# A selective-scan stage on one Trainium2 core: every fourth product with B moved to GpSimd, the row scatters put at the scan's end, and a new order of steps

## Chip, cores and metric

The kernel runs on one core of one Trainium2 chip. The metric is the device time of one execution in microseconds (us). Five engines work side by side, each through its own instructions in order: TensorE (PE, with PEld its weight loads), VectorE (DVE), ScalarE (ACT), GpSimd (POOL) and SyncE (SP, which here only issues transfers). They wait for one another on semaphores.

## What is computed

Four layers over x[8, 512, 256], each added to its input after a layer norm. The first is a Mamba block, and its scan is what the change touches:

```python
dt = softplus(dt @ dt_proj_w + dt_proj_b)          # [B, L, 512]
A = -exp(A_log)                                    # [512, 16]
dA = exp(dt[..., None] * A)                        # "decay"
dBu = (dt * u)[..., None] * Bm[:, :, None, :]      # "drive": the product with B
s_t = dA_t * s_{t-1} + dBu_t                       # the scan over L = 512 steps
y_t = sum_n s_t * C_t                              # product with C, sum over 16 states
y = (y + u * D_param) * silu(gate);  out = y @ out_proj_w
```

After it come causal attention with a gated MLP of 1024, a gated linear attention over chunks of 64 (GLA), and a mixture of 32 experts of which each token takes 4.

## The kernel before

The batch has 8 sequences. A sequence has two parts: its scan part (the Mamba block) and its rest part (attention, MLP, GLA and the expert routing's input). The kernel is a software pipeline: the scan part of sequence 0 alone, then seven turns in each of which the rest of sequence t is interleaved with the scan of sequence t+1, then the rest of sequence 7. Turn 0 stands by itself, turns 1 to 6 are one loop body. Then all experts run over rows that the routing has scattered to DRAM, and a last stage sums four expert rows per token.

On every engine both parts are generators that yield between steps. `weave` (L106) interleaves them by a table of numbers, `ORDER` (L55): so many steps of the rest, so many of the scan, and so on. Each engine has its own row of numbers; `LAST` (L71) does this for the last rest. The order on an engine is thus fixed when the program is built.

The scan of a sequence is cut in 32 units (`unit_of`, L99): a unit is one tile of 128 channels and two of the 16 states, as 128 x 1024 numbers. Units 0 to 15 alternate between channel tiles 0 and 1, units 16 to 31 between 2 and 3. Each unit passes through:

- decay on ACT (L970, two exponentials), two buffers;
- drive on DVE (L1239): `dtu` times a row pair of B that was broadcast from DRAM to all partitions, four buffers (`NDRIVE`);
- the scan instruction on DVE (L1207), in place on the drive buffer;
- the product with C on DVE (L1216), in the same buffer;
- the sum over states on PE (L1738, products with the identity into one PSUM bank).

DVE issues them as scan u, drive u+1, product u. The next drive of a buffer waits until PE has summed the unit that lay in it (`unit_summed`). The B and C rows are loaded by SP (L576), two units to a load and two slots; a load waits until the drives, or the products, of the load before last in its slot are done.

Ahead of the units stand, in the scan part: the norm of the three projections, whose sums of squares DVE forms (L1178, `a_ss`) and whose scale POOL computes (L764 to L767, `a_rr`); DVE multiplies with it (L1184). Then PE transposes and projects, ACT and POOL form softplus (L775 to L783 on POOL, four instructions for each of four channel tiles, all 128 x 512), and DVE forms `dtu` = dt * u (L1191).

Routing of the sequence whose rest ended a turn earlier also lies in the scan part ("late"). DVE ends it with L1327 (`routed`), and POOL then issues 16 indirect transfers (L750, `late_part`), which scatter the rows of `stage` to DRAM. In POOL's program these 16 stand between `a_off` and the scale `a_rr`. The rest of a sequence ends with a norm that ACT writes into `stage` (L1099), after the scatters of the sequence before have landed.

In the rest part the names used below are: the attention's score units with their row maxima on DVE (L1380, 22 of them) and four additions after them (L1389), exponentials on ACT (L1017), the MLP's eight tiles (DVE L1418), the end of the MLP (L1352), and in GLA the running sum (L1431), the scaled queries (L1440), the states (L1454, L1459), sums of squares (L1471, `g_ss`), their scale on POOL (L731 and L733, `g_rr`), its use on DVE (L1478, L1480), and at the turn's end the addition of the Mamba block's output to x (L1227).

Of the kernel before, what the change touches and what calls it, by code (L numbers as in the profile page):

```python
# [18 lines left out]
ALU = mybir.AluOpType  # L19
# [4 lines left out]
P = 128  # L24
# [31 lines left out]
    "SP": [0, 1, 4, 10, 1, 1, 2, 1, 1, 1, 1, 6, 1],  # L56
    "POOL": [1, 1, 1, 27, 7],
    "ACT": [2, 2, 4, 1, 1, 1, 1, 7, 1, 1, 1, 7, 1, 3, 1, 1, 2, 2, 2, 1, 1, 9, 9, 1, 7, 1, 3, 1, 1, 1, 4, 1, 4,
        2, 3, 1, 7, 1, 2, 1, 2, 1, 1, 1, 2, 1, 1, 1, 1, 1, 1, 1, 2, 1, 1, 1, 2, 1, 2, 1, 1, 1, 6, 1, 2, 1, 1, 1,
        4, 4, 1, 1, 6, 1, 2, 1, 4],  # L60
    "DVE": [2, 1, 1, 9, 1, 5, 34, 1, 6, 1, 9, 11, 1, 15, 1, 1, 3, 2, 3, 4, 2, 1, 1, 2, 1, 2, 1, 3, 1, 2, 4, 2,
# [10 lines left out]
    "POOL": [0, 1, 2, 12, 1, 1, 2, 3, 4],  # L72
    "ACT": [0, 2, 1, 2, 98],
    "DVE": [0, 1, 2, 3, 1, 3, 2, 1, 118],
# [20 lines left out]
NU = NPAIR * NCT  # L95
LAG = 1


def unit_of(u):  # L99


    tile = u // (2 * NPAIR) * 2 + u % 2
    return u // 2, u % (2 * NPAIR) // 2, tile

# [146 lines left out]
def build(nc, counted, x, w, wt, mod_b, wo, g_gk2, g_norm, out):  # L251


    with ExitStack() as ctx:
# [229 lines left out]
        drive_ready = Signal(sem("drive_ready"), NU)  # L484
# [61 lines left out]
        def _(sp):  # L546
# [9 lines left out]
            def scan_in(turn):  # L556
# [11 lines left out]
                for load in range(2 * NPAIR):  # L568
                    yield
                    pair, slot = load % NPAIR, load % 2  # L570
                    for g, used in enumerate((drive_ready, unit_done)):


                        if load >= 2 or not isinstance(turn, int) or turn:
                            sp.wait_ge(used.sem, used.at(turn, 2 * max(0, load - 1)))
                        sp.dma_start(bc[:, slot, g], rows[g, 2 * pair:2 * pair + 2, :].partition_broadcast(P)).then_inc(bc_in[g][slot].sem, 16)  # L576
# [84 lines left out]
        def _(pool):  # L661
# [79 lines left out]
            def late_part(late):  # L741


                for j in range(TOPK * NT):
                    yield
                    if late is not None:
                        if j == 0:
                            pool.wait_ge(lv.sem, lv.named(late, "routed"))
                            apart(pool)
# [3 lines left out]
            def scan_part(turn, late):  # L753
# [6 lines left out]
                yield from late_part(late)  # L760
# [1272 lines left out]
```

## Time and profile before

| quantity | value |
|---|---|
| device time, median of 3 runs | 3230.65 us (3229.12 to 3234.72) |
| device time of the profiled execution | 3229.89 us |
| its span, first to last instruction | 3228.1 us |
| PE busy | 2572.7 us (80%) |
| DVE busy | 2166.8 us (67%) |
| ACT busy | 1342.2 us (42%) |
| POOL busy | 768.5 us (24%) |
| mean granted TensorE clock | 0.883 of 2.4 GHz |
| scan of sequence 0 alone, up to its last addition | 248.5 us |
| turn 0 (no routing in it) | 333.7 us |
| turns 1 to 6 | 328.6 to 331.4 us each |
| last rest | 286.3 us |
| experts, then sums | 312.5 and 63.1 us |

The shares are means over stages with different limits: the scan of sequence 0 alone, the turns, the last rest and the experts. Busy time of an engine tells what it did; what a stage is worth is read from the waits in it, that is, the idle time before an instruction and the engine named as its releaser.

### The profile page before, as it was taken

Reading aid. Unit: us, or ns where it says so; the run is one execution under the profiler, and the core shown is the slowest. Engines: PE = TensorE matmul, PEld = TensorE weight load, DVE = VectorE, ACT = ScalarE, POOL = GpSimd, SP = SyncE. Lnnn points to the kernel's source line nnn. Section 1 sums busy time; section 2 is a strip of 40 time slices with the busy share of each in tenths; the row PEclk is TensorE's granted clock in tenths of the full one; section 3 lists DMA queues with packets and bytes.
Section 4 is the critical chain, followed back from the end, with each engine's and each line's share of the span. In section 5 each row is a group of like instructions: output and inputs, shape, how many; then the busy total and the mean of one; then the engine's idle time right before and its main releaser. Section 6 shows DMA issues by size and latency. Waiting matters only on the chain. (4 is left out here: it accounts for less than half of the span.)

```text
span 3228.1 us, 37378 instructions
## 1 busy us (share of the span) xinstructions
PE 2572.7 (80%) x11114; PEld 1331.0 (41%) x11114; DVE 2166.8 (67%) x2950; ACT 1342.2 (42%) x2116; POOL 768.5 (24%) x725
## 2 busy tenths in 40 slices
PE   4558897889688977897799779976997798639990
PEld 2114343534353434443444344444434433337770
DVE  1994778587757885787578767876687830236566
ACT  3223555354435543554346524652465212313330
POOL 3200301240115011501150115011411110235554
PEclk8678898999889988998899889998999869769995
DMA  2220221122102310231123211221122320055558
GB/s 96 98 99 7 79 97 59 40 88 103 59 31 86 109 66 29 74 114 67 35 68 105 71 48 61 100 75 55 55 89 87 114 54 20 12 155 162 165 158 325
DMA packets 119730, 275.58 MB, mean 85 GB/s; under 512 B 14272, under 2 KB 62800, under 8 KB 119392
## 3 DMA queue, kind: packets, MB, share of 16 engines
q1 hardware_dynamic: 103392, 232.23, 21.3%
q0 software_dynamic: 13824, 38.55, 3.4%
q10 hardware_dynamic: 2304, 2.20, 0.2%
q8 instruction: 107, 1.75, 0.2%
q14 instruction: 103, 0.84, 0.1%
HBM read 220.95 MB, written 51.98 MB: 85 GB/s over the span
## 5 line engine op out<-in xcount | busy, mean ns | idle before, releaser
L1738 PE MATMUL bank<-scan,ident 128*128 128x512 f32 x1024 | 564.2, 682 | 113.3 <-DVE scan L1216 72.8
L1207 DVE TENSOR_TENSOR_SCAN scan<-scan 128x1024 f32<-128x1024 f32 x256 | 600.8, 2347 | 69.4 <-ACT scan L970 63.3
L970 ACT ACTIVATE scan<-scan,resident 128x511 f32<-128x511 f32 x512 | 338.9, 712 | 371.2 <-DVE scan L1207 365.8
L1738 PEld LDWEIGHTS bank<-scan,ident 128*128 128x128 f32 x1024 | 203.4, 213 | 367.9 <-issue 227.1
L1216 DVE TENSOR_TENSOR scan<-scan 128x1024 f32<-128x1024 f32 x256 | 328.6, 1284 | 35.0 <-PE bank L1643 29.5
L1239 DVE TENSOR_TENSOR scan<-scan 128x1024 f32<-128x1024 f32 x256 | 324.3, 1267 | 40.9 <-PE bank L1738 35.7
L731 POOL TENSOR_SCALAR rs<-mv 128x4 f32<-128x4 f32 x24 | 10.3, 428 | 1247.4 <-DVE off L1151 1247.4
L1380 DVE TENSOR_REDUCE rest<-bank 128x2 f32<-128x1024 f32 (+3 forms) x176 | 197.3, 1128 | 104.7 <-PE bank L1797 101.9
L1643 PE MATMUL bank<-hT,wslot 128*128 128x512 f32 x512 | 248.6, 608 | 10.4 <-DVE rest L1407 7.8
L1017 ACT ACTIVATE rest<-bank 128x2048 f32<-128x2048 f32 (+3 forms) x128 | 157.9, 1234 | 180.9 <-PE bank L1817 180.9
L1792 PE MATMUL bank<-rest 32*128 32x384 f32 (+3 forms) x1024 | 208.2, 511 | 3.6 <-DVE rest L1380 2.5
L750 POOL DMA_INDIRECT rows_dram<-stage,slot_at x128 | 125.5, 981 | 310.8 <-DVE chosen L1327 267.2
L1643 PE MATMUL bank<-xT,resident 128*128 128x512 f32 (+1 forms) x352 | 178.9, 648 | 17.1 <-ACT hT L990 13.4
L875 ACT ACTIVATE scan<-bank 128x512 f32<-128x512 f32 x112 | 65.3, 595 | 303.0 <-PE bank L1632 198.8
L1632 PE MATMUL bank<-ident,rest 128*128 128x128 f32 x352 | 68.7, 364 | 148.5 <-DVE rest L1445 76.9
L840 POOL DMA_INDIRECT y_dram<-rest,y_at x160 | 153.4, 959 | 123.5 <-DVE rest L1578 121.0
L1643 PE MATMUL bank<-scan,resident 128*128 128x512 f32 x320 | 150.8, 612 | 6.0 <-ACT scan L875 2.7
L1643 PEld LDWEIGHTS bank<-hT,wslot 128*128 128x128 f32 x512 | 91.0, 190 | 147.9 <-issue 142.8
L1947 PE MATMUL bank<-scan,rest 128*128 x640 | 144.1, 348 | 0.0
L1632 PEld LDWEIGHTS bank<-ident,rest 128*128 128x128 f32 x352 | 57.2, 190 | 164.1 <-issue 118.0
L1108 ACT ACTIVATE rest<-bank 128x256 f32<-128x256 f32 x160 | 61.3, 383 | 150.0 <-PE bank L1938 150.0
L1756 PE MATMUL bank<-wslot,rest 128*128 128x256 f32 x512 | 121.5, 381 | 1.8 <-PE bank L1738 1.7
(270 smaller groups left out, 4163.9 us busy)
## 6 DMA issues: line engine op xcount, KB each, us to landing
scan<-bc_dram SPq DMA_DIRECT2D x256, 512.0 KB, 3.7
wslot<-wt SPq DMA_DIRECT2D x64, 384.0 KB, 3.5
rest<-rows_dram SPq DMA_DIRECT2D x160, 134.0 KB, 2.2
scan<-y_dram SPq DMA_DIRECT2D x32, 512.0 KB, 9.8
scan<-wt SPq DMA_DIRECT2D x4, 1536.0 KB, 9.9
resident<-w SPq DMA_DIRECT2D x1, 4528.5 KB, 13.2
xa<-x SPq DMA_DIRECT2D x8, 512.0 KB, 3.7
x_dram<-xb SPq DMA_DIRECT2D x8, 512.0 KB, 3.5
```

The source lines that it names most:

```text
L840: g.indirect_dma_start(y_dram, bass.IndirectOffsetOnAxis(ap=y_at[:, b % (2 * NYS):b % (2 * NYS) + 1], axis=0), ys[:, b % NYS], None).then_ ...
L970: i = a.activation(decay[:, unit % 2, n, 1:], dt[:, c, 1:], ACT.Exp, scale=a_neg[:, c, 2 * pair + n:2 * pair + n + 1])
L1017: a.activation(probT[:, u % NPT, :, 0:SEQ - j * P], banks(("ST", u))[:, :, 0:SEQ - j * P], ACT.Exp)\
L1207: d.tensor_tensor_scan(flat, decay[:, unit % 2].rearrange("p n t -> p (n t)"), flat, 0.0, ALU.mult, ALU.add).then_inc(decay_used.sem, 1)
L1216: d.tensor_tensor(drive[:, unit % NDRIVE], drive[:, unit % NDRIVE], bc[:, load % 2, 1], ALU.mult).then_inc(unit_done.sem, 1)
L1239: d.tensor_tensor(drive[:, unit % NDRIVE], dtu[:, c].unsqueeze(1).broadcast_to([P, 2, SEQ]), bc[:, load % 2, 0], ALU.mult).then_inc(drive_ ...
L1380: d.tensor_reduce(nmax[:, t, heads, r].rearrange("p i r -> p r i"), banks(("S", u))[:, :, 0:n * width].rearrange("p r (i k) -> p r i k", i=n),
L1632: m = t_.transpose(b[0:src.shape[1], cols], src, ident[0:src.shape[0], 0:src.shape[0]])
L1643: m = t_.matmul(b[0:rows, cols], lhsT, rhs, start=(i == 0), stop=(i == len(pairs) - 1))
L1738: m = t_.matmul(A.bank(("y", c)), ident[:, :], drive[:, unit % NDRIVE, n], start=(pair == 0 and n == 0), stop=(pair == NPAIR - 1 and n == 1))
L1792: t_.matmul(b[:, k, at:at + width], qT[rows, i, t * P:(t + 1) * P], kT[rows, i, 0:width], start=(i == heads.start), stop=False, skip_group ...
L1947: m = t_.matmul(bank[2 + b % 2][:, 0:2 * EI].rearrange("p (g i) -> p g i", g=2), xTb[:, b % 2, c * P:(c + 1) * P], weights, start=(c == 0) ...
```

## The change

Three things change. Of the 32 drives of a sequence, those of units 3, 7, 11, ... 31 (`POOL_DRIVES`, eight) are computed by POOL and counted in a semaphore of their own, `pool_drive`; DVE's scan of such a unit waits on that, and SP's loads of B wait on both semaphores. In POOL's scan part the scatters are taken from ahead of the scale and put behind everything: scale, softplus, eight drives, then 16 scatters, each of which also waits until a given number of scans is done (one for the first, 31 for the last). `ORDER` and `LAST` hold new numbers. Nothing is added to or taken from the arithmetic.

```diff
 ORDER = {
-    "POOL": [1, 1, 1, 27, 7],
+    "POOL": [0, 1, 2, 16, 1, 1, 2, 1, 1, 12, 1, 5, 2],
...
+POOL_DRIVES = range(3, NU, 4)
...
+def drives(by_pool, before):
+    return sum(1 for u in range(before) if (u in POOL_DRIVES) == by_pool)
...
-        drive_ready = Signal(sem("drive_ready"), NU)
+        drive_ready = Signal(sem("drive_ready"), drives(False, NU))
+        pool_drive = Signal(sem("pool_drive"), drives(True, NU))
...
+                        if (load >= 2 or not isinstance(turn, int) or turn) and g == 0:
+                            sp.wait_ge(drive_ready.sem, drive_ready.at(turn, drives(False, done)))
+                            apart(sp)
+                            if drives(True, done) or not isinstance(turn, int) or turn:
+                                sp.wait_ge(pool_drive.sem, pool_drive.at(turn, drives(True, done)))
+                        elif load >= 2 or not isinstance(turn, int) or turn:
+                            sp.wait_ge(unit_done.sem, unit_done.at(turn, done))
...
-            def late_part(late):
+            def late_part(late, turn=None):
...
+                        if turn is not None:
+                            pool.wait_ge(decay_used.sem, decay_used.at(turn, j * NU // (TOPK * NT) + 1))
+                            apart(pool)
                         g.indirect_dma_start(rows_dram, bass.IndirectOffsetOnAxis(ap=slot_at[:, j:j + 1], axis=0),
                                              stage[:, j % NT], None).then_inc(scattered.sem, 16)
...
                 marked("a_off", offsets(sp_, turn, a_off, a_rs, s))
-                yield from late_part(late)
                 yield
                 pool.wait_ge(sv.sem, sv.named(turn, "a_ss"))
...
+                for unit in POOL_DRIVES:
+                    yield
+                    load, _, c = unit_of(unit)
+                    pool.wait_ge(bc_in[0][load % 2].sem, bc_in[0][load % 2].at(turn, 16 * (load // 2 + 1)))
+                    apart(pool)
+                    pool.wait_ge(sv.sem, sv.named(turn, f"dtu{c}"))
+                    if unit >= NDRIVE:
+                        apart(pool)
+                        pool.wait_ge(unit_summed.sem, unit_summed.at(turn, unit - NDRIVE + 1))
+                    g.tensor_tensor(drive[:, unit % NDRIVE], dtu[:, c].unsqueeze(1).broadcast_to([P, 2, SEQ]), bc[:, load % 2, 0], ALU.mult).then_inc(pool_drive.sem, 1)
+                yield from late_part(late, turn)
...
-                    dve.wait_ge(drive_ready.sem, drive_ready.at(turn, unit + 1))
+                    made = pool_drive if unit in POOL_DRIVES else drive_ready
+                    dve.wait_ge(made.sem, made.at(turn, drives(unit in POOL_DRIVES, unit + 1)))
...
-                    if unit + 1 < NU:
+                    if unit + 1 < NU and unit + 1 not in POOL_DRIVES:
                         yield
                         drive_unit(turn, unit + 1)
```

POOL in the loop body, from the norm ahead of the scan to the first softplus instruction; before:

```order
L739 TENSOR_TENSOR a_off<-a_off,a_rs 128x4
L748 ISA
L750 DMA rows_dram<-stage,slot_at 135296x268 x16
L762 REGISTER_ALU
L764 TENSOR_SCALAR a_ss<-a_ss 128x4
L765 TENSOR_SCALAR a_ss<-a_ss 128x8
L766 REGISTER_ALU
L767 TENSOR_TENSOR a_ss<-a_ss,minus_half 128x12
L773 REGISTER_ALU
L775 TENSOR_SCALAR scan<-scan 128x512
```

The same place now:

```order
L753 TENSOR_TENSOR a_off<-a_off,a_rs 128x4
L778 REGISTER_ALU
L780 TENSOR_SCALAR a_ss<-a_ss 128x4
L781 TENSOR_SCALAR a_ss<-a_ss 128x8
L782 REGISTER_ALU
L783 TENSOR_TENSOR a_ss<-a_ss,minus_half 128x12
L789 REGISTER_ALU
L791 TENSOR_SCALAR scan<-scan 128x512
```

The 16 scatters no longer stand ahead of the scale.

POOL in the loop body, the end of a turn, from the GLA gate's product with its norm weight to the scale `g_rr`; before:

```order
L816 TENSOR_TENSOR rest<-rest 128x512
L818 ISA
L820 TENSOR_TENSOR rest<-rest,gnorm 128x256 x4
L823 REGISTER_ALU
L731 TENSOR_SCALAR g_ss<-g_ss 128x16
L732 REGISTER_ALU
L733 TENSOR_TENSOR g_ss<-g_ss,minus_half 128x16
```

The same place now, first the drive of unit 31 with the first scatter, then the eleventh scatter with the scale:

```order
L847 TENSOR_TENSOR rest<-rest,gnorm 128x256 x4
L803 REGISTER_ALU
L808 REGISTER_ALU
L809 TENSOR_TENSOR scan<-scan 128x1024
L762 ISA
L765 REGISTER_ALU
L767 DMA rows_dram<-stage,slot_at 135296x268
```

```order
L765 REGISTER_ALU
L767 DMA rows_dram<-stage,slot_at 135296x268
L850 REGISTER_ALU
L745 TENSOR_SCALAR g_ss<-g_ss 128x16
L746 REGISTER_ALU
L747 TENSOR_TENSOR g_ss<-g_ss,minus_half 128x16
```

Between the drive of unit 31 and the scale `g_rr` now lie eleven scatters; the other five follow the scale.

DVE at the same place, from the first sum of squares on to the gated output (turn 0, whose order is that of the loop body); before, where the scan is L1207, the drive L1239 and the product with C L1216:

```order
L1471 TENSOR_REDUCE g_ss<-hT 128x4
L1207 SCALAR_TENSOR_TENSOR scan<-scan 128x1024
L1471 TENSOR_REDUCE g_ss<-hT 128x4 x2
L1239 TENSOR_TENSOR scan<-scan 128x1024
L1471 TENSOR_REDUCE g_ss<-hT 128x4
L1216 TENSOR_TENSOR scan<-scan 128x1024
L1478 TENSOR_TENSOR n_all<-n_all,g_ss 128x256 x4
L1480 TENSOR_TENSOR n_all<-n_all,rest 128x1024
```

Now, where they are L1235, L1267 and L1244:

```order
L1235 SCALAR_TENSOR_TENSOR scan<-scan 128x1024
L1499 TENSOR_REDUCE g_ss<-hT 128x4 x2
L1244 TENSOR_TENSOR scan<-scan 128x1024
L1235 SCALAR_TENSOR_TENSOR scan<-scan 128x1024
L1499 TENSOR_REDUCE g_ss<-hT 128x4
L1506 TENSOR_TENSOR n_all<-n_all,g_ss 128x256
L1244 TENSOR_TENSOR scan<-scan 128x1024
L1506 TENSOR_TENSOR n_all<-n_all,g_ss 128x256 x2
L1235 SCALAR_TENSOR_TENSOR scan<-scan 128x1024
L1506 TENSOR_TENSOR n_all<-n_all,g_ss 128x256
L1508 TENSOR_TENSOR n_all<-n_all,rest 128x1024
```

Before, the scans around the last sum of squares are those of units 28 and 29; now they are 29, 30 and 31. Counted along DVE's whole turn, 23 scans stood ahead of the scaled queries (L1440) and 26 do now; at the first row that closes attention (L1395) it was 8 and is 10. PE has the sums of eight units between the first MLP tile and the last one's products before, and of six now.

## Rows read from the trace of the kernel before

**Rows 1.** Windows by turn: stretch, length, each engine's busy time and instructions.
```profile
core 0: us, PE busy (x) PEld busy (x) DVE busy (x) ACT busy (x) POOL busy (x), PEclk, DMA share, GB/s
0.00:248.50 248.50, 132.01 (x256) 55.22 (x256) 173.54 (x141) 71.97 (x112) 46.90 (x75) 0.77 0.26 95
248.50:582.20 333.70, 282.00 (x1181) 136.33 (x1182) 235.97 (x248) 155.97 (x223) 55.24 (x46) 0.90 0.19 64
910.80:1242.20 331.40, 279.70 (x1207) 138.93 (x1207) 244.16 (x285) 156.94 (x226) 71.37 (x64) 0.91 0.21 71
```

**Rows 2.** Windows by stage of turn 2, columns as in rows 1.
```profile
930.00:968.00 38.00, 37.87 (x153) 22.57 (x153) 20.45 (x54) 18.58 (x34) 1.55 (x2) 1.00 0.01 3
968.00:1003.00 35.00, 32.74 (x179) 13.95 (x178) 25.76 (x27) 10.30 (x16) 19.85 (x20) 0.99 0.37 123
1003.00:1056.00 53.00, 46.95 (x362) 19.36 (x361) 45.67 (x30) 36.23 (x44) 25.84 (x14) 0.88 0.20 70
1068.00:1135.00 67.00, 65.97 (x177) 32.30 (x178) 53.46 (x44) 36.81 (x43) 0.00 (x0) 1.00 0.30 101
1135.00:1167.00 32.00, 25.57 (x74) 13.24 (x72) 23.40 (x26) 19.98 (x29) 7.97 (x7) 0.89 0.18 64
```

**Rows 3.** Timeline of DVE, one undisturbed unit: start, length, instruction [idle before, releaser].
```profile
1035.22 2.28 DVE L1207 TENSOR_TENSOR_SCAN scan<-scan 128x1024 f32<-128x1024 f32 x1
1037.42 1.20 DVE L1239 TENSOR_TENSOR scan<-scan 128x1024 f32<-128x1024 f32 x1
1038.54 1.21 DVE L1216 TENSOR_TENSOR scan<-scan 128x1024 f32<-128x1024 f32 x1
1039.67 2.28 DVE L1207 TENSOR_TENSOR_SCAN scan<-scan 128x1024 f32<-128x1024 f32 x1
```

**Rows 4.** Timeline of DVE, from the sums of squares to the scan's start.
```profile
967.46 0.69 DVE L1178 TENSOR_REDUCE a_ss<-scan 128x4 f32<-128x512 f32 x1 [2.15 <-ACT scan L936]
...
1006.70 1.09 DVE L1191 TENSOR_TENSOR scan<-scan 128x512 f32<-128x512 f32 x1 [0.36 <-POOL scan L783]
1012.68 1.09 DVE L1191 TENSOR_TENSOR scan<-scan 128x512 f32<-128x512 f32 x1 [4.90 <-POOL scan L783]
...
1014.94 3.24 DVE L1207 TENSOR_TENSOR_SCAN scan<-scan 128x1024 f32<-128x1024 f32 x1
1018.11 2.22 DVE L1239 TENSOR_TENSOR scan<-scan 128x1024 f32<-128x1024 f32 x1
```

**Rows 5.** Two lines of the final sums, on DVE and POOL: durations in ns, min/median/max.
```profile
L1586 DVE TENSOR_TENSOR scan<-scan x8: 3243/3244/3245, 3169.6 to 3220.5; 128x1024 f32<-128x1024 f32 x8
L846 POOL TENSOR_TENSOR scan<-scan x8: 3369/3377/3378, 3168.4 to 3219.3; 128x1024 f32<-128x1024 f32 x8
```

**Rows 6.** Timeline of POOL: first and last of 16 scatters, then the scale.
```profile
966.15 1.11 POOL L750 DMA_INDIRECT rows_dram<-stage,slot_at  x1 [36.93 <-DVE chosen L1327]
...
985.26 0.96 POOL L750 DMA_INDIRECT rows_dram<-stage,slot_at  x1 [0.30 <-issue]
...
986.85 2.30 POOL L767 TENSOR_TENSOR a_ss<-a_ss,minus_half 128x12 f32<-128x12 f32 x1
```

**Rows 7.** Timeline of all engines in the last rest: scatters beside DVE.
```profile
2785.35 1.22 DVE L1431 TENSOR_TENSOR_SCAN rest<-chunk_starts,rest 128x512 f32<-128x512 f32 x1 [22.27 <-POOL rest L816]
2785.47 1.97 POOL L750 DMA_INDIRECT rows_dram<-stage,slot_at  x1 [0.16 <-issue]
...
2789.03 1.23 POOL L750 DMA_INDIRECT rows_dram<-stage,slot_at  x1 [0.30 <-issue]
```

**Rows 8.** Timelines of DVE (first and last row) and POOL in GLA, turn 2.
```profile
1173.29 0.69 DVE L1440 SCALAR_TENSOR_TENSOR rest<-rest 128x512 f32<-128x512 f32 x1 [3.50 <-ACT rest L1069]
...
1212.92 2.92 POOL L733 TENSOR_TENSOR g_ss<-g_ss,minus_half 128x16 f32<-128x16 f32 x1
...
1215.96 1.43 DVE L1478 TENSOR_TENSOR n_all<-n_all,g_ss 128x256 f32<-128x256 f32 x4 [3.20 <-POOL g_ss L733]
```

**Rows 9.** Groups by line, PE's sums over states: busy us, mean ns.
```profile
L1738 PE MATMUL bank<-scan,ident 128*128 128x512 f32 x1024 | 564.2, 682 | 113.3 <-DVE scan L1216 72.8 <-DVE scan L1344 36.3 <-DVE rest L1459 2.5
```

More of the change, by code:

```diff
@@ L55 @@
 ORDER = {
-    "SP": [0, 1, 4, 10, 1, 1, 2, 1, 1, 1, 1, 6, 1],
-    "POOL": [1, 1, 1, 27, 7],
[L58 to L61, printed above, removed]
[5 rows of a table removed]
+    "SP": [0, 1, 1, 3, 1, 7, 1, 1, 2, 1, 2, 1, 2, 6, 1],
+    "POOL": [0, 1, 2, 16, 1, 1, 2, 1, 1, 12, 1, 5, 2],
+    "ACT": [0, 1, 6, 1, 1, 1, 1, 3, 1, 2, 1, 2, 3, 3, 2, 3, 2, 20, 5, 1, 6, 2, 6, 1, 1, 1, 2, 1, 8, 1, 3, 1, 3,
+        1, 4, 1, 1, 1, 1, 1, 4, 1, 1, 1, 2, 2, 4, 2, 1, 1, 2, 1, 1, 1, 2, 1, 1, 1, 3, 1, 2, 1, 6, 1, 1, 1, 1, 1,
+        3, 1, 2, 1, 6],
+    "DVE": [2, 1, 1, 4, 1, 6, 1, 1, 1, 1, 5, 1, 1, 1, 4, 1, 21, 1, 8, 1, 7, 1, 1, 12, 1, 16, 2, 1, 1, 1, 1, 3,
[5 rows of a table added]
 }
 LAST = {
-    "POOL": [0, 1, 2, 12, 1, 1, 2, 3, 4],
-    "ACT": [0, 2, 1, 2, 98],
-    "DVE": [0, 1, 2, 3, 1, 3, 2, 1, 118],
+    "POOL": [0, 1, 2, 4, 1, 10, 4, 2, 2],
+    "ACT": [0, 2, 1, 1, 1, 1, 97],
+    "DVE": [1, 1, 1, 5, 1, 1, 1, 1, 119],
     "PE": [0, 3, 2, 1, 162],
@@ L570, in scan_in @@
                     pair, slot = load % NPAIR, load % 2
-                    for g, used in enumerate((drive_ready, unit_done)):
-                        if load >= 2 or not isinstance(turn, int) or turn:
-                            sp.wait_ge(used.sem, used.at(turn, 2 * max(0, load - 1)))
+                    done = 2 * max(0, load - 1)
+                    for g in range(2):
+                        if (load >= 2 or not isinstance(turn, int) or turn) and g == 0:
[5 more added lines that the diff above has]
+                            sp.wait_ge(unit_done.sem, unit_done.at(turn, done))
                         sp.dma_start(bc[:, slot, g], rows[g, 2 * pair:2 * pair + 2, :].partition_broadcast(P)).then_inc(bc_in[g][slot].sem, 16)
```

10 rows, old and new, of the table ORDER are left out of this document.

## The prediction

> **What bounds the kernel now.** I read the windows by turn first: turn 2 lasts 331.4 us, PE is busy for 279.7 of them and DVE for 244.2 [rows 1]. Neither fills the turn, so the windows by stage come next [rows 2]. From 930 to 1003 PE is the bound (37.87 of 38, then 32.74 of 35 us), and again in the MLP (65.97 of 67). In attention, 1003 to 1056, PE has 46.95 and DVE 45.67 of 53 us: both are near their limit, and the scan units set DVE's pace there. After 1135 PE thins out (25.57 of 32), and the turn's end hangs on GLA's chain through DVE, ACT and POOL with the scan units that are left. The timelines then give the prices. One undisturbed unit takes DVE 4.45 us (1035.22 to 1039.67), of which the drive takes 1.12, from its start to the product's [rows 3]. In the scan of sequence 0 alone (the first 248.5 us) DVE does little else than units, so that it is the bound there.
>
> Two things are late in a turn. The sums of squares are formed at 967.46 [rows 4], but POOL is then in its 16 scatters (966.15 to 986.22, 20.1 us, 1.26 each) and finishes the scale only at 989.15 [rows 6]. So softplus is late, and DVE waits for it twice, 4.90 us the second time, until the scan starts at 1014.94 [rows 4].
>
> The other thing to see is what DVE and POOL do to each other. In the final sums DVE's addition of 128x1024 takes 3.244 us beside POOL's of the same size [rows 5]; such an instruction alone takes 1.2 [rows 3]. That is 2.02 us lost to one POOL instruction. At the scan's start, beside softplus, the scan instruction takes 3.24 instead of 2.28 and the drive 2.22 instead of 1.20 [rows 3, 4]: about 1.0 for each POOL instruction of half that size. It works the other way too: a scatter takes 0.96 alone [rows 6], but 1.97 and 1.23 beside DVE instructions with two operands in SBUF [rows 7]. So the two engines exclude each other for such instructions.
>
> The Trainium skill ("SBUF — State Buffer", section "SBUF: two separate sides") says the same: a GpSimd instruction and a DVE instruction with two SBUF inputs take one port pair in turns, each for its whole length. By that rule a drive moved to POOL spares DVE nothing while DVE has such work waiting. The trace agrees, with the 3.244 us. By that rule a moved drive stands at +0.9 us (2.02 lost, 1.12 spared), as I take it below where DVE is full; without it at -1.12, and all 64 drives of the run would come out 64 x 2.02 = 129 us lower. "Perfetto Trace Analysis", section "Optimizing Scalar/DVE Operations", of the same skill concludes that moving work between these two might not help; the first rival below is that case.
>
> **The change part by part, for a turn of the loop.** I sum along the path in two stretches: from the turn's start (910.8) to GLA's scaled queries (1173.29 [rows 8], 262.5 us in), and from there to its end (68.9 us).
>
> First stretch. (a) Scale ahead of the scatters. Without them the scale would end 2.9 us after the sums of squares, at about 971.3 instead of 989.15, 17.8 earlier. The new order puts four of the 22 score units ahead of the routing; the scores' stretch has 32.74 us of PE for about 22 units [rows 2], 1.5 each, so 6 us of this are given back. That leaves about 12, but the scan is still behind the last of the four additions after the scores, which ends at 1006.3 (the first `dtu` starts after a wait of 0.36 at 1006.70 [rows 4]), and PE was too full there for that to come much earlier. The scan starts at about 1008 instead of 1014.94: **-7**. At worst it gains 0, at best 12. (b) Drives. Each of the eight takes 1.12 from DVE and costs it up to 2.02 by the lock; nothing if POOL runs in a gap. In attention DVE has hardly a gap (45.67 of 53), so I take the full price for units 3, 7 and 11: 3 x 0.9 = **+2.7** (bounds 3 x -1.12 to +2.7). In the MLP and up to the queries (units 15, 19, 23) DVE idles 13.5 of 67 and 8.6 of 32 us, which covers 3 x 0.9; taken at nothing, and +2.7 if that cover is used up by the units that the new order brings here. (c) Units moved forward. Two more units lie ahead of attention's end, where DVE sets the pace: 2 x 4.45 = **+8.9**. Their sums leave the MLP, where PE is the bound: a unit costs PE 564.2/256 = 2.2 us [rows 9], so **-4.4**. The third moved unit falls in the idle time just named. Sum of the stretch: -7 + 2.7 + 8.9 - 4.4 = **+0.2**.
>
> Second stretch. (d) Three units fewer, 26 instead of 23 scans being done: DVE has no gap here worth naming, so 3 x 4.45 = **-13.4**. (e) Units 27 and 31 by POOL: 2 x 0.9 = **+1.8** (from -2.2). (f) The new wait. The scale `g_rr` now stands on POOL behind the drive of unit 31 and eleven scatters. DVE waits for that scale with nothing in between but what stands behind it: the product of unit 30, the scan of unit 31, the gated output, and through it PE's last projections. Eleven scatters take 11 x 1.26 = 13.9 us alone. While they run, DVE has scans 28, 29 and 30 with two products and two drives, 3 x 2.20 + 2 x (1.13 + 1.12) = 11.1, and four short sums, some 12.4 us. Beside those a scatter takes about 0.64 more (mean of 1.01 and 0.27 [rows 6, 7]), 1.9, so six or seven are done by then, and 4.5 x 1.26 = 5.7 remain; with the product of unit 28 that hid 1.1 us of the 3.20 wait before [rows 8] and has none in its place now, **+7** (0 if the drive of unit 31 comes early, 13 if each scatter meets a scan). Sum: -13.4 + 1.8 + 7 = **-4.6**.
>
> A turn of the loop: +0.2 - 4.6 = -4.4; six turns **-26**. Turn 0 has no scatters, so (f) is 0, and its scan starts a little later after its scores, which gives one us more in (a): 0.2 - 1 - 11.6 = **-12**. The scan of sequence 0 alone: DVE is the bound and has only instructions of two operands, 8 x 0.9 = **+7** (from -9). The last rest has no drives; ten scatters (12.6 us) now stand on POOL ahead of GLA's softplus, but behind the norm from which ACT and PE must first make the gate, so I take nothing (0 to +12.6). Experts and sums are unchanged. SP's added wait holds loads of B behind drives that POOL has done well ahead of their use, also nothing; queued behind it are the MLP's weights, for which PE would wait.
>
> Sum: -26 - 12 + 7 = -31 against the profiled execution's 3229.89 us (span 3228.1), which stands 0.8 us below the median of the runs: **3198 us**.
>
> **Rivals.** *The lock at its dearest (slower).* All eight drives cost 0.9, the cover in the MLP is used up by the moved units (4.45 + 2.7 more in the first stretch), and each scatter meets a scan: 1.97 + 0.30 each, 25 us, 12.6 late (5.6 more in the second). Per turn -4.4 + 7.2 + 5.6 = +8.4, six times +50; turn 0 -12 + 7 = -5; sequence 0 +7: 3282 us. For it: the 3.244 us and the 1.97; against it: the idle 13.5 us in the MLP. It decides from about 5 us per turn on; half of it is no change.
>
> *The scale is not what holds the scan.* Then the change does not do what it says: softplus or the decays stay late for another reason (PE now has two more score units between the transposes and the first projection pair's successors). (a) is 0: seven turns x +7 = +49 on the forecast: 3247 us. For it: 12 us of the 17.8 are gone only by estimates; against it: the two waits on POOL [rows 4] are plain.
>
> *POOL fits in the gaps.* Drives cost nothing and (f) is about 0: per turn -4.4 - 3 x 2.02 - 2 x 2.02 - 7 = -21.5; turn 0 -22; sequence 0 -9: 3070 us; with half of that, 3134. For it: PE and ACT make DVE wait now and then, and POOL could start then. Against it: 45.67 of 53.
>
> **How the numbers follow.** Forecast, between 3160 and 3224 us: 0.46. POOL in the gaps, wholly or in part, 3070 to 3160: 0.17. The scale not in the way: 0.14, of which 0.10 where (a) gives a part and the time stays within 0.2%, and 0.04 near 3247. The lock at its dearest, in part or in whole, 3236 to 3282: 0.23. So the range is 3135 to 3255 us. Faster by over 0.2% (which is about what a measurement of this kernel can tell from no change): 0.63. Within 0.2%: 0.10. Slower: 0.27.
>
> **What would show it.** Right: in a loop turn the scale on POOL starts within a us of the sums of squares; the first scan starts about 97 us into the turn instead of 104; DVE instructions beside a POOL drive are some 2 us longer; DVE waits for `g_rr` for 8 to 12 us instead of 3.20, behind scatters of over 1 us; the turn is near 327, turn 0 near 322, sequence 0 near 255. Wrong: the first scan still starts at 104 or later (a), no stretched instructions (b, e), `g_rr` in time (f), or an MLP in which PE waits for DVE (c). If PE's granted clock in the busy stretches falls from the 1.00 of rows 2, every PE-bound term is mis-sized.

## The result and the profile after

The changed kernel takes 3179.96 us (median of 7 runs, 3175.42 to 3183.97), the kernel before 3229.14 (8 runs on the same chip, 3221.92 to 3234.72): ratio 0.985, 95% interval 0.984 to 0.986. It is faster by 49 us, where 31 were forecast. The profiled execution took 3180.77 us (span 3179.2), 49.1 less than the one of before.

The windows by turn of the changed kernel (stretch, length, busy time of each engine, then the granted clock and DMA; the scan of sequence 0, turn 0, turn 2 and turn 3) answer to [rows 1]:

```profile
0.00:257.00 257.00, 132.24 (x256) 55.30 (x256) 182.15 (x134) 72.02 (x112) 83.37 (x83) 0.79 0.25 87
257.00:570.90 313.90, 272.63 (x1179) 133.38 (x1179) 236.11 (x239) 147.22 (x217) 78.71 (x54) 0.92 0.20 68
895.40:1222.50 327.10, 275.94 (x1207) 136.41 (x1207) 244.62 (x276) 148.63 (x220) 104.31 (x72) 0.92 0.21 72
1222.50:1554.20 331.70, 281.44 (x1207) 138.78 (x1207) 244.13 (x277) 148.74 (x220) 104.32 (x72) 0.90 0.20 71
```

Stage by stage, from the last addition of each sequence's scan to the next:

| stage | before, us | after, us | difference | forecast |
|---|---|---|---|---|
| scan of sequence 0 | 248.5 | 257.0 | +8.5 | +7 |
| turn 0 | 333.7 | 313.9 | -19.8 | -12 |
| turns 1 to 6 | 1984.0 | 1969.7 | -14.3 | -26 |
| last rest | 286.3 | 259.5 | -26.8 | 0 |
| experts and sums | 375.6 | 379.1 | +3.5 | 0 |
| sum | | | -48.9 | -31 |

DVE works as long as before (244.62 us in turn 2, 244.16 in [rows 1]) though it has nine instructions fewer: what eight drives spared came back as longer instructions.

**The scale.** It now follows the sums of squares at once; before, it started 18 us after them, behind the scatters of [rows 6]. POOL in turn 2 of the changed kernel, timeline (start, length, instruction, idle before it and releaser):

```profile
958.66 0.19 POOL L780 TENSOR_SCALAR a_ss<-a_ss 128x4 f32<-128x4 f32 x1 [44.28 <-DVE a_ss L1206]
```

DVE there, with the first scan at 993.91, 98.5 us into the turn (104.1 in [rows 4]), and no wait for softplus ahead of the products `dtu` (L1218, L1191 in [rows 4]) any more:

```profile
961.61 0.69 DVE L1211 TENSOR_TENSOR scan<-scan,a_ss 128x512 f32<-128x512 f32 x1 [0.49 <-POOL a_ss L783]
...
990.03 1.54 DVE L1218 TENSOR_TENSOR scan<-scan 128x512 f32<-128x512 f32 x1
...
993.91 2.48 DVE L1235 TENSOR_TENSOR_SCAN scan<-scan 128x1024 f32<-128x1024 f32 x1
```

**The new wait.** In place of the 3.20 us of [rows 8] DVE now waits 11.47 for `g_rr`, behind scatters that last up to 3.54 us beside scans. When the wait begins, at 1190.84, the fifth of the eleven is still running. DVE's row, then POOL's, turn 2:

```profile
1202.31 0.42 DVE L1506 TENSOR_TENSOR n_all<-n_all,g_ss 128x256 f32<-128x256 f32 x1 [11.47 <-POOL g_ss L747]
```

```profile
1176.15 2.35 POOL L809 TENSOR_TENSOR scan<-scan 128x1024 f32<-128x1024 f32 x1 [8.49 <-PE bank L1766]
1178.67 2.90 POOL L767 DMA_INDIRECT rows_dram<-stage,slot_at  x1 [0.17 <-issue]
...
1187.77 3.54 POOL L767 DMA_INDIRECT rows_dram<-stage,slot_at  x1 [0.30 <-issue]
...
1197.93 0.96 POOL L767 DMA_INDIRECT rows_dram<-stage,slot_at  x1 [0.30 <-issue]
...
1199.25 2.93 POOL L747 TENSOR_TENSOR g_ss<-g_ss,minus_half 128x16 f32<-128x16 f32 x1
```

**A drive on POOL.** In the scan of sequence 0 DVE has no gap. POOL's drive takes 6.68 us there, of which 4.45 pass while DVE runs a drive, a product and a scan at their usual lengths, and then DVE's drive is stretched from 1.20 to 3.31. DVE, then POOL:

```profile
172.60 2.29 DVE L1235 TENSOR_TENSOR_SCAN scan<-scan 128x1024 f32<-128x1024 f32 x1
174.80 3.31 DVE L1267 TENSOR_TENSOR scan<-scan 128x1024 f32<-128x1024 f32 x1
```

```profile
170.35 6.68 POOL L809 TENSOR_TENSOR scan<-scan 128x1024 f32<-128x1024 f32 x1 [12.32 <-PE bank L1766]
```

In a turn it is less even. The drives of units 3, 7 and 11 in turn 2, in attention:

```profile
1001.83 4.33 POOL L809 TENSOR_TENSOR scan<-scan 128x1024 f32<-128x1024 f32 x1
1026.20 3.41 POOL L809 TENSOR_TENSOR scan<-scan 128x1024 f32<-128x1024 f32 x1 [20.04 <-PE bank L1766]
1043.03 2.36 POOL L809 TENSOR_TENSOR scan<-scan 128x1024 f32<-128x1024 f32 x1 [13.42 <-PE bank L1766]
```

Beside the first DVE's drive takes 3.31 us; the scan ahead of it takes 3.35, but it starts while POOL's last softplus instruction still runs, which stretches it. Beside the third nothing is stretched. Over DVE's instructions beside POOL's drives, each against its undisturbed length and without that scan, it is 4.0 us for these three, 4.6 for units 15, 19 and 23 and 1.2 for the last two: 9.8 us for the eight, against 9.0 spared.

**The last rest.** The 26.8 us lie where the forecast had nothing, and 16.7 of them in the scores: from the first maximum's start to the last one's it is 26.7 us instead of 43.4. Windows of the kernel before, ahead of the fall of the clock, in it and at its end; the granted clock is the third column from the right:

```profile
2602.00:2606.00 4.00, 3.33 (x25) 1.99 (x26) 3.32 (x7) 0.00 (x0) 2.06 (x2) 1.00 0.10 34
2606.00:2646.00 40.00, 38.62 (x119) 12.49 (x116) 20.85 (x19) 0.00 (x0) 9.61 (x10) 0.50 0.11 38
...
2658.00:2662.00 4.00, 3.89 (x32) 1.46 (x32) 0.00 (x0) 1.27 (x2) 0.00 (x0) 0.64 0.00 0
```

The same stretch of the changed kernel:

```profile
2574.00:2580.00 6.00, 6.00 (x50) 3.47 (x48) 4.85 (x4) 0.00 (x0) 0.00 (x0) 1.00 0.01 3
2580.00:2602.00 22.00, 20.74 (x108) 7.40 (x106) 19.51 (x19) 0.00 (x0) 0.00 (x0) 1.00 0.00 1
```

Before, the clock fell to its half level (1.2 of 2.4 GHz) at 2606, 40 us after the last addition, and stayed there for some 55 us, through nearly all scores and into the first products of attention. What came ahead of the fall: five short instructions of the routing (L1321 to L1327) stood on DVE between the first maximum of the scores and the second, and PE waited 0.67 us for a bank. DVE, then PE, kernel before:

```profile
2600.62 1.23 DVE L1380 TENSOR_REDUCE rest<-bank 128x8 f32<-128x1024 f32 x1 [19.56 <-PE bank L1797]
...
2602.53 0.19 DVE L1327 TENSOR_TENSOR chosen<-chosen,scan 128x32 bf16<-128x32 bf16 x1
2602.91 2.36 DVE L1380 TENSOR_REDUCE rest<-bank 128x8 f32<-128x1024 f32 x2 [0.19 <-DVEq L1338]
```

```profile
2604.19 1.13 PE L1792 MATMUL bank<-rest 32*128 32x256 f32 x8 [0.67 <-DVE rest L1380]
```

The new table `LAST` has the whole routing ahead of the scores (it ends 17.6 us after the last addition; the first maximum starts at 33.8).

**Turn 0** has a part of the same kind. Before, 22 us of its scores ran at the half level; in the changed kernel that stretch has a clock of 0.95, and the first scan comes at 92.8 us instead of 109.1. One window of each, before and after:

```profile
312.50:334.50 22.00, 22.00 (x69) 7.31 (x66) 12.27 (x14) 0.63 (x2) 0.00 (x0) 0.50 0.00 0
```

```profile
321.00:343.00 22.00, 19.77 (x89) 6.91 (x89) 16.33 (x15) 14.99 (x22) 12.36 (x9) 0.95 0.37 117
```

**Turns 3 and 6** of the changed kernel went the other way: 331.7 and 332.0 us, where the other loop turns after the first take 326.9 to 327.5. In both the clock fell for 6 to 7 us in the scores and the first scan came 3.3 to 3.7 us later. Turn 3, then the same stretch of turn 2, with the same lull of PE ahead of it (5.75 and 5.65 of 6 us):

```profile
1283.50:1289.50 6.00, 5.75 (x39) 2.99 (x37) 4.39 (x8) 0.77 (x2) 2.66 (x3) 1.00 0.00 1
1289.50:1296.50 7.00, 6.60 (x19) 3.11 (x18) 3.00 (x6) 2.03 (x4) 0.00 (x0) 0.52 0.20 59
...
956.40:962.40 6.00, 5.65 (x37) 2.85 (x36) 4.39 (x9) 0.77 (x2) 2.66 (x3) 1.00 0.01 1
962.40:969.40 7.00, 6.70 (x34) 2.95 (x34) 4.43 (x7) 4.63 (x7) 0.19 (x1) 1.00 0.34 109
```

### The profile page after: what moved, and what is told of

Its sections match the earlier page's. It is cut to its first block and busy times, and to the rows that moved or that the text cites. A ratio compares the mean times of both kernels' runs of the same rounds, so it can differ in the third digit from the quotient of the medians.

```text
span 3179.2 us, 37966 instructions
## 1 busy us (share of the span) xinstructions
PE 2534.4 (80%) x11114; PEld 1312.8 (41%) x11114; DVE 2174.9 (68%) x2886; ACT 1284.1 (40%) x2074; POOL 1024.7 (32%) x789
## 5 line engine op out<-in xcount | busy, mean ns | idle before, releaser
L1766 PE MATMUL bank<-scan,ident 128*128 128x512 f32 x1024 | 553.8, 672 | 194.1 <-DVE scan L1244 182.4
L1235 DVE TENSOR_TENSOR_SCAN scan<-scan 128x1024 f32<-128x1024 f32 x256 | 598.2, 2337 | 33.0 <-ACT scan L997 24.5
L809 POOL TENSOR_TENSOR scan<-scan 128x1024 f32<-128x1024 f32 x64 | 205.1, 3204 | 851.4 <-PE bank L1766 851.4
L1244 DVE TENSOR_TENSOR scan<-scan 128x1024 f32<-128x1024 f32 x256 | 375.0, 1465 | 13.7 <-DVE rest L1446 8.6
L1267 DVE TENSOR_TENSOR scan<-scan 128x1024 f32<-128x1024 f32 x192 | 269.0, 1401 | 27.0 <-PE bank L1671 18.6
L1671 PE MATMUL bank<-xT,resident 128*128 128x512 f32 (+1 forms) x352 | 188.6, 682 | 20.8 <-ACT hT L1017 13.4
L767 POOL DMA_INDIRECT rows_dram<-stage,slot_at x128 | 174.8, 1366 | 71.6 <-issue 44.0
L1820 PE MATMUL bank<-rest 32*128 32x384 f32 (+3 forms) x1024 | 186.9, 467 | 3.7 <-DVE rest L1408 2.0
L1063 ACT ACTIVATE rest<-bank 128x512 f32<-128x512 f32 x64 | 38.2, 597 | 225.9 <-PE bank L1671 225.0
```

The lines of the kernel that those rows point to most:

```text
L767: g.indirect_dma_start(rows_dram, bass.IndirectOffsetOnAxis(ap=slot_at[:, j:j + 1], axis=0), stage[:, j % NT], None).then_inc(scattered.se ...
L809: g.tensor_tensor(drive[:, unit % NDRIVE], dtu[:, c].unsqueeze(1).broadcast_to([P, 2, SEQ]), bc[:, load % 2, 0], ALU.mult).then_inc(pool_d ...
L1235: d.tensor_tensor_scan(flat, decay[:, unit % 2].rearrange("p n t -> p (n t)"), flat, 0.0, ALU.mult, ALU.add).then_inc(decay_used.sem, 1)
L1244: d.tensor_tensor(drive[:, unit % NDRIVE], drive[:, unit % NDRIVE], bc[:, load % 2, 1], ALU.mult).then_inc(unit_done.sem, 1)
L1267: d.tensor_tensor(drive[:, unit % NDRIVE], dtu[:, c].unsqueeze(1).broadcast_to([P, 2, SEQ]), bc[:, load % 2, 0], ALU.mult).then_inc(drive_ ...
L1671: m = t_.matmul(b[0:rows, cols], lhsT, rhs, start=(i == 0), stop=(i == len(pairs) - 1))
```

## The experiments

Ratios are to the kernel before on the same chip, with 95% intervals. It took 3226.9 us (median) beside both orders of the last rest, the early `g_rr` and the drives on DVE, 3232.5 beside the lull, the doubled drives, the scatters ahead of the scale and the first of the two earlier places, and 3231.5 beside the second. Differences between two changed kernels are of their medians; where the ratios give another size, it stands in brackets.

### The order of the last rest, alone

```diff
 LAST = {
-    "DVE": [0, 1, 2, 3, 1, 3, 2, 1, 118],
+    "DVE": [1, 1, 1, 5, 1, 1, 1, 1, 119],
...
```

The rows of POOL, ACT and DVE of the new `LAST` (PE's row is the same in both), in the kernel before:

> The kernel before with one thing of the changed kernel: its order of the last rest (the table LAST). Theory A (TensorE's granted clock in the last rest's scores): in the kernel before the clock was at the half level from 40 to 95 us after the last OUT while the scores ran, in the changed kernel only in two stretches of 4 us; the new order takes the lull away that comes before the fall, so the part after the last OUT falls from 662 to about 639 us and the time from 3229 to about 3206 us, with nothing else changed. Theory B (the forecast: the order of the last rest is worth nothing; where the clock falls is not set by it): 3229 us within 0.2%, with the fall at 40 us still there.

Measured: 3204.09 us, ratio 0.993 (0.990 to 0.995), -23 us. The time after the last addition is 643.3 us instead of 661.9, and 22 us of the scores have a clock of 1.00:

```profile
2606.00:2628.00 22.00, 20.61 (x107) 7.38 (x106) 19.59 (x18) 0.00 (x0) 0.00 (x0) 1.00 0.00 1
```

And the reverse, the old `LAST` in the changed kernel:

> The changed kernel with the order of the last rest of the kernel before. Theory A: the half clock in the scores of the last rest is back, +23 us, about 3203 us. Theory B: 3180 us within 0.2%, the clock as in the changed kernel.

Measured: median 3199.81 us, ratio 0.992 (0.989 to 0.994), +20. The six runs stand apart: four of 3199 to 3210 us with a mean clock of 0.883 to 0.887, two of 3182 and 3183 with 0.892 and 0.895. The profiled execution is one of the two, and its scores ran at the full level, although the routing stands between the first two maxima again and PE has the same wait of 0.67 us behind it:

```profile
2576.72 1.13 PE L1820 MATMUL bank<-rest 32*128 32x256 f32 x8 [0.67 <-DVE rest L1408]
```

```profile
2577.00:2600.00 23.00, 22.61 (x124) 8.60 (x122) 20.16 (x19) 0.00 (x0) 10.67 (x12) 1.00 0.20 72
```

So with the old order the clock falls in some executions and not in others: by their times and mean clocks, in four of these six. With the new order no profile of this case, of the eight that have it without a lull put in, shows the long fall. Theory A holds in this form: the order changes how often the clock falls, but that the wait of 0.67 us brings the fall is not shown. Which of the three rows does it is not shown either; POOL's row also moves the last rest's scatters out of the scores. About 23 of the 49 us come from the last rest's order, a part of the change that has nothing to do with the drives.

### A lull in the scores

```diff
+                    if isinstance(turn, int) and turn == BATCH - 1 and u == 2:
+                        for again in range(4):
+                            d.tensor_reduce(nmax[...], ..., negate=True).then_inc(lull, 1)
+                            dve.wait_ge(lull, again + 1)
                     d.tensor_reduce(nmax[...], ..., negate=True).then_inc(B.freed_sem(("S", u)), 1)
```

> The changed kernel with a lull put into the scores of the last rest: ahead of the maximum of the third score unit DVE forms the same maximum four times more, about 4.8 us in which PE runs out of banks. Theory A (after a lull of PE in the scores the clock falls to the half level and stays there as long as only scores run): the half clock from about 45 to 90 us after the last OUT, +17 to +24 us: 3197 to 3205 us, as in the kernel before. Rival (the lull costs itself alone): +5, 3185 us, with the clock at full level again within a few us.

Measured: 3205.96 us, ratio 0.992 (0.990 to 0.994), +26 (24) on the changed kernel. The windows of the scores, from the stretch ahead of the lull:

```profile
2570.00:2579.00 9.00, 6.92 (x60) 4.14 (x58) 5.13 (x5) 0.60 (x1) 0.00 (x0) 1.00 0.01 2
2579.00:2628.00 49.00, 43.18 (x140) 16.36 (x141) 27.27 (x26) 0.00 (x0) 0.00 (x0) 0.51 0.00 0
```

PE waits 4.97 us for DVE, the clock falls, and it stays at the half level from 40 to 88 us, with PE busy again at once. The part after the last addition takes 665.8 us, against 661.9 in the kernel before. Theory A holds; a lull of under 5 us cost some 25.

### The new wait for `g_rr`

```diff
-    "POOL": [0, 1, 2, 16, 1, 1, 2, 1, 1, 12, 1, 5, 2],
+    "POOL": [0, 1, 2, 16, 1, 1, 2, 1, 1, 6, 1, 11, 2],
```

> The changed kernel with POOL's norm of GLA's output (g_rr) after five scatters instead of eleven; the other six scatters behind it. Theory A (step f: the scatters ahead of g_rr are on the path): DVE's wait for g_rr falls from 11.5 to about 4 us in each of six turns, a turn is some 7 us shorter, 6 x -7 = -42: about 3138 us. Rival: the gated output and the projections behind it then wait for PE, for the gate or for DVE slowed by the later scatters: the wait falls, but the time stays between 3165 and 3180 us.

Measured: 3137.36 us, ratio 0.972 (0.970 to 0.974), -43. The wait is 3.88 us:

```profile
1188.66 0.42 DVE L1506 TENSOR_TENSOR n_all<-n_all,g_ss 128x256 f32<-128x256 f32 x1 [3.88 <-POOL g_ss L747]
```

Loop turns in which the clock did not fall take 317.8 to 321.7 us. Theory A holds to the size: 43 / 6 = 7.1 us a turn, where step (f) took 7. No other wait took its place.

### The drives back on DVE

POOL's eight drives are left out, its steps for them stay empty, and DVE and SP wait on `drive_ready` alone. DVE's order:

```diff
-                    if unit + 1 < NU and unit + 1 not in POOL_DRIVES:
-                        yield
+                    if unit + 1 < NU:
+                        if unit + 1 not in POOL_DRIVES:
+                            yield
                         drive_unit(turn, unit + 1)
```

> The changed kernel with all 32 drives of a sequence on DVE again, each of the eight moved ones in the place of its scan, the orders of work unchanged. Theory A (steps b and e, the two engines exclude each other): the scan of sequence 0 falls from 257.0 to 248.5 us, and each of seven turns by 4.5 us: about 3140 us. Rival (a drive moved to POOL spares DVE its 1.12 us, since POOL finds gaps): 8 x 1.12 = 9 us more in each of seven turns: about 3243 us, with only sequence 0 shorter. Between them, where the MLP's cover decides: 3172 us (sequence 0 alone).

Measured: 3126.98 us, ratio 0.970 (0.967 to 0.972), -53 (-49). The sign is theory A's, but the turns tell another story than its sum. The scan of sequence 0, turn 0 and turn 3:

```profile
0.00:245.20 245.20, 126.04 (x256) 51.10 (x256) 173.45 (x141) 71.97 (x112) 46.91 (x75) 0.81 0.26 92
245.20:559.30 314.10, 271.58 (x1178) 133.44 (x1178) 235.08 (x247) 147.17 (x217) 56.50 (x46) 0.92 0.20 68
...
1197.50:1518.40 320.90, 276.73 (x1207) 137.62 (x1207) 244.07 (x284) 148.57 (x220) 82.00 (x64) 0.92 0.21 73
```

Sequence 0 is 11.8 us shorter. Turn 0 is not shorter at all (314.1 and 313.9), and from the first scan to GLA's queries a loop turn takes 161.0 us with and without the drives. The loop turns gain 6 us for another reason: with no drive of unit 31 to wait for, POOL's first scatter comes 20 us earlier (263 instead of 283 us into the turn) and `g_rr` is in time, after a wait of 3.55 us:

```profile
1175.67 0.42 DVE L1495 TENSOR_TENSOR n_all<-n_all,g_ss 128x256 f32<-128x256 f32 x1 [3.55 <-POOL g_ss L744]
```

Against the kernel with the early `g_rr`, which has its drives on POOL and `g_rr` in time, the turns are equal (turn 3: 321.7 and 320.9). So the drives on POOL cost a turn nothing and gain it nothing: either DVE has time where they fall, or two prices balance.

### Each of POOL's drives twice

```diff
+                    s = sp_.step(g.tensor_tensor(drive[:, unit % NDRIVE], ..., ALU.mult).then_inc(sp_.sem, 1))
+                    pool.wait_ge(sp_.sem, sp_.at(turn, s))
                     g.tensor_tensor(drive[:, unit % NDRIVE], ..., ALU.mult).then_inc(pool_drive.sem, 1)
```

> The kernel with g_rr after five scatters (3137 us), with each of POOL's eight drives per sequence issued twice, the same product into the same place. It prices what one POOL instruction of 128x1024 takes from DVE, with nothing spared. Theory A (the exclusion of step b, on the path everywhere): in the scan of sequence 0 a drive costs 2.0 to 2.2 us, 257.3 to about 275 us; in a turn the mean stretch that the changed kernel shows, 1.3 us a drive, comes in full, 8 x 1.3 = +10 us: 3137 + 18 + 7 x 10 = 3225 us. Theory B (in the turns the drives fall where DVE is not late; the zero that the run with the drives on DVE showed for turn 0 is cover, not a balance of two prices): sequence 0 the same +18, the turns +0 to +3 us: 3155 to 3176 us.

Measured: 3232.19 us, ratio 1.001 (0.999 to 1.003), +95 on the kernel that it was made from. The scan of sequence 0 and turn 0:

```profile
0.00:274.70 274.70, 132.98 (x256) 55.83 (x256) 197.24 (x134) 71.98 (x112) 111.44 (x91) 0.79 0.24 82
274.70:597.80 323.10, 275.17 (x1179) 134.19 (x1179) 247.75 (x239) 147.54 (x217) 109.65 (x62) 0.92 0.20 66
```

Sequence 0 has +17.4 us, 2.2 a drive; turn 0 +9.1; turn 2 takes 331.2 instead of 319.8, +11.4. Within turn 2, +7.3 have come by the MLP's first tile (three drives, 2.4 each), next to nothing more by GLA's queries (three drives in the MLP), and +3.8 after them (two, 1.9 each). The time is theory A's, 3232 against 3225. But theory B has a part of it: in the MLP DVE is not late, and three of eight drives there cost nothing. In attention and at the end of a turn, a second POOL instruction of this size is paid in full, though not by exclusion alone: DVE's scan of unit 7 waits 2.34 us for the doubled drive itself, and the wait for `g_rr`, which stands behind the drive of unit 31, grows from 3.88 to 5.15. The scan of unit 7, turn 2:

```profile
1066.45 2.29 DVE L1237 TENSOR_TENSOR_SCAN scan<-scan 128x1024 f32<-128x1024 f32 x1 [2.34 <-POOL scan L811]
```

### The scatters ahead of the scale again

```diff
                 marked("a_off", offsets(sp_, turn, a_off, a_rs, s))
+                yield from late_part(late)
                 yield
...
-                yield from late_part(late, turn)
```

with the drives on DVE and POOL's row of `ORDER` changed so that all else keeps its place:

> The kernel with all drives on DVE (3127 us), with the sixteen scatters put back ahead of the scale on POOL, as in the kernel before. Theory A (step a: the scale's lateness reaches the scan): the scale waits about 20 us for the scatters, the first scan of a loop turn goes from 98 to 104 or later, to 112 at most: 6 x (+6 to +14), 3163 to 3211 us, turn 0 (no scatters) unchanged. Rival (the scale is not what holds the scan): 3127 us, or a few us less, since the end of the turn is free of scatters.

Measured: 3253.23 us, ratio 1.007 (1.004 to 1.009), +126 (119) on the kernel that it was made from, far above what theory A gave. Turn 0 stays at 314.8 us; the loop turns take 337 to 345, and the first scan comes at 120 us instead of 98. DVE's wait for the scale, then a window of the time that PE waits too, turn 2:

```profile
986.79 0.69 DVE L1200 TENSOR_TENSOR scan<-scan,a_ss 128x512 f32<-128x512 f32 x1 [19.55 <-POOL a_ss L781]
```

```profile
972.00:996.00 24.00, 8.11 (x22) 3.62 (x22) 3.66 (x6) 3.56 (x5) 11.70 (x13) 0.50 0.29 98
```

The mechanism of step (a) is right and larger than I had it. In the new order PE's transposes of the scaled values stand between score units, so a late scale stops PE itself: it has 8.11 us of work in the 24 of the window, and that runs at the half clock. The scale ends 19.0 us later in turn 2 than with the drives on DVE alone, and the first scan comes 21.5 us later: the whole lateness reaches the scan.

### Scatters at two earlier places

Both with the drives on DVE; only POOL's row of `ORDER` differs. First ten scatters behind the norm ahead of GLA, two ahead of `g_rr`:

```diff
-    "POOL": [0, 1, 2, 16, 1, 1, 2, 1, 1, 12, 1, 5, 2],
+    "POOL": [0, 1, 2, 16, 1, 13, 2, 2, 1, 0, 1, 4, 2],
```

> The kernel with all drives on DVE (3127 us), with ten of the sixteen scatters moved forward on POOL into the MLP, two ahead of GLA's gate norm and four behind g_rr. Theory A (a turn's end is freed of scatters, which there lie beside DVE's scans; the MLP has idle POOL and some DVE slack): 0 to -3 us a turn, 3109 to 3127 us. Rival (the scatters stretch DVE's scans and products in the MLP, and PE waits for the units' sums): up to +3 us a turn, 3127 to 3145 us.

Measured: 3149.04 us, ratio 0.974 (0.971 to 0.978), +22 (15). The place was not what I had taken it for: that norm comes only after the MLP, at 227.6 us, and the ten scatters hold POOL when GLA's gate wants it. The gate's softplus, which starts 251 us into the turn (246 with the drives on DVE alone), follows them without a gap:

```profile
1136.76 1.96 POOL L824 TENSOR_SCALAR rest<-rest 128x512 f32<-128x512 f32 x1
```

So it says nothing of scatters in the MLP. Second, ten of them ahead of that norm:

```diff
+    "POOL": [0, 1, 2, 29, 1, 0, 2, 0, 1, 2, 1, 4, 2],
```

> The kernel with all drives on DVE (3127 us), with ten of the sixteen scatters on POOL right behind softplus, ahead of the norm before GLA, so that they run from attention through the MLP as the scan goes on; two ahead of g_rr and four behind it. Theory A (the scatters beside the last scans cost a turn's end 2 to 3 us: from GLA's queries to the turn's end it takes 61.7 us in a loop turn and 59.2 in turn 0, which has none; and nothing waits on POOL before the norm): 6 x -2.5 = -15, about 3112 us. Rival (that stretch is not shortened, or the scatters in attention and the MLP hold DVE by as much): 3127 us. Third: they hold DVE where it sets the pace, +1 us a turn or more: 3133 us and over.

Measured: 3129.34 us, ratio 0.969 (0.968 to 0.970), as with the drives on DVE alone (0.970). The first scatter starts at 106 us, the loop turns keep 320.8 to 321.1 where the clock did not fall, and GLA's part is as long as before. The rival holds: once `g_rr` is in time, the ten scatters cost the turn no more beside the last scans than where they now lie.

The fastest kernels of the case are this one, at 0.969, and the one with the drives on DVE alone, at 0.970: the changed kernel without its drives on POOL.

## Why the prediction was right, and where it was wrong

The time lay in the range and the sign was right, but about half of the 49 us came from a stage that I had at nothing. That the sum came within 18 us all the same is partly luck: the last rest and turn 0 gave some 35 us more than forecast, the loop turns 12 less.

**The last rest** is the step that failed: "The last rest has no drives [...] so I take nothing (0 to +12.6)". It gave -26.8, outside my bounds and on their other side. I weighed only what the scatters' new place on POOL does there and did not read what the new rows of `LAST` do on DVE: they take the routing out from between the first two maxima of the scores, and with it goes a short wait of PE. The long fall of the clock goes too; that this wait brought it is not shown, since one execution had the wait and no fall. The run with `LAST` alone gives -23 us, the old `LAST` in the changed kernel +20, and a lull put in +24 to +26. I had warned of a clock that falls, but did not look at where it already fell: the window from 2606 to 2646 at 0.50 stood in the trace of before.

**Turn 0**, -12 forecast, -19.8 measured. The rest is again the scores at the half level before. From the first to the last maximum they took 42.0 us in turn 0 and 32.0 in turn 2; in the changed kernel it is 40 us in both, with more put between them. That the order of projections among the scores is what ended the fall there is read from the two traces; no run tested it alone.

**The loop turns**, -4.4 each forecast. Four of them became 3.6 to 4.3 us shorter; the two with a fall in the scores became 0.8 and 0.9 longer, which is most of what is missing in the -14.3. But the -4.4 was right by terms that make up for each other (turn 2, where no run is named):

- (a) -7 forecast, -5.6 measured (first scan at 104.1 and 98.5). The mechanism stands by the run with the scatters ahead of the scale.
- (b) and (e), +2.7 and +1.8 forecast, about 0 measured: with the drives on DVE attention ends within 0.3 us of the same time, and turn 0 takes the same. I priced each drive by [rows 5], where two instructions of full length meet. But the third drive of a turn stretched nothing, and the last two took 1.2 us for 2.24 spared. The cover in the MLP was there, as the doubled drives show.
- (c) +8.9 - 4.4 = +4.5 forecast. From the first scan to the MLP's first tile (L1418, L1446 now) it is 67.2 us instead of 58.9, +8.3; from there to the queries 93.8 instead of 99.5, -5.7. Of the two together the drives are nothing, by the run with them on DVE.
- (d) -13.4 forecast. From the queries to the turn's end it is 67.6 us instead of 68.9, -1.3. With +7.1 for (f) and 0 for (e) that leaves -8.4: three units fewer there are not worth their full 4.45 us. Turn 0, which has no scatters, agrees: 58.5 instead of 68.3, -9.8 for (d) and (e).
- (f) +7 forecast, 7.1 measured by moving `g_rr` forward, and DVE's wait of 11.47 in the 8 to 12 us that I gave for it. The working was a little short: four scatters were done when DVE came to wait, not six or seven, as one beside scans took up to 3.54 us and not 1.6.

**The scan of sequence 0**, +7 forecast, +8.5 measured. Here DVE is full and a drive costs 2.2 us by the run with each drive twice, for 1.12 spared; step (b) had 2.02. The kernels of this case with the drives on DVE take 245.2 to 249.2 us there, those with each of them once on POOL 257.0 to 257.7.

**The rivals.** "POOL fits in the gaps" falls for sequence 0 and holds for a part of the drives in a turn. "The lock at its dearest" falls; but the run with each drive twice shows how near it was: eight more POOL instructions a sequence take 95 us, and the time is that of the kernel before. "The scale is not what holds the scan" falls with the scatters put back.

What the Trainium skill says in "Perfetto Trace Analysis", section "Optimizing Scalar/DVE Operations", that moving work between DVE and GpSimd might not help, held here: the headline of the change, eight drives on POOL, costs about 10 us in sequence 0, nothing in the turns by itself, and as long as `g_rr` stands behind the scatters another 6 us a turn, since the drive of unit 31 holds them back. What made the kernel faster is the rest of it.

## What to carry to other kernels

Read every table of an order against every engine, also in the stage that the change does not speak of, and read the granted clock of the kernel before stage by stage: a PE-bound stretch at the half level was worth 23 us here, though no engine's work changed. A move of work between DVE and POOL is to be priced as a balance, the time spared against the stretch beside it, and where an instruction lands in a queue can cost more than the instruction: here `g_rr` behind eleven scatters instead of five cost 43 us, the eight drives of sequence 0 about 10. When a term is priced by a row from elsewhere, a run that doubles it and a run that takes it away tell cover from balance; either alone did not.

## What the runs showed of the hardware

**The clock in the scores.** After a wait of 0.67 us in the kernel before, or of 4.97 us put in, the clock fell to 1.2 GHz and stayed there for 48 to 55 us although PE, in the kernel before, was busy for 38.62 of 40 us. In that time PE ran score matmuls (`32*128` in its rows) with short ones between them. It rose after the scores had ended: at 2661 us in the kernel before, 17 us behind their last product, at 2627 in the run with the lull, 5 us behind it; in turn 0 and in turns 3 and 6 it rose while projections of 128x512 ran. I had taken a busy PE for a PE at full clock. The same lull came ahead of a fall in two turns of the changed kernel and not in the other four, and the wait of 0.67 us ahead of the fall in the profile of before and not in that of the old `LAST`, so that the lull alone does not decide.

**POOL waits as well.** A drive on POOL takes 2.35 us at the least and up to 6.68 beside DVE's chain, median 3.26. A scatter takes 0.96 us alone, up to 3.54 beside scans and products, while DVE loses nothing to it: from 1183.15 to 1188.33, beside three scatters, its scan, drive and product take the usual 2.28, 1.20 and 1.21 us, and the run with ten scatters moved into attention and the MLP has turns of the same length.
